# Linear-attention stage: the bias row added by a one-row matmul per tile in a block of its own, instead of by VectorE passes over X

### What does this kernel compute?

```python
def _L1_attn_ref(x, Wq, bq, Wk, bk, Wv, bv, gamma):
    EPS = 1e-06
    def _l2_norm(t):
        inv = 1.0 / jnp.linalg.norm(t, ord=2, axis=-2)
        return t * inv[:, None, :]
    B, C, L = x.shape
    Q = x @ Wq.T + bq
    K = x @ Wk.T + bk
    V = x @ Wv.T + bv
    Q = jnp.transpose(_l2_norm(Q), (0, 2, 1))
    K = _l2_norm(K)
    tailor_sum = 1.0 / (L + jnp.einsum('bnc,bc->bn', Q, jnp.sum(K, axis=-1) + EPS))
    value_sum = jnp.sum(V, axis=-1)[:, :, None]
    matrix = jnp.einsum('bmn,bcn->bmc', K, V)
    matrix_sum = value_sum + jnp.einsum('bnm,bmc->bcn', Q, matrix)
    weight_value = matrix_sum * tailor_sum[:, None, :]
    return x + gamma * weight_value

# in reference():
x = x + _L1_attn_ref(_layernorm(x, axis=-1), L1_attn_Wq, L1_attn_bq, ...)
```

### Which lines change?

The spread tile bvw and its semaphores go. The matmul for r takes bv itself (one column) and makes a single row, which VectorE copies from PSUM to SBUF (rrow). The block then ends, and a second block does the products: for each of the 16 tiles TensorE runs xn M and, accumulated into the same PSUM region, a matmul of a one-row tile of ones with rrow. VectorE adds each chunk of products to X and makes no bias passes. `k.end_norm()` only moves two Python counters.

```diff
-        bvw = sb("bvw", [P, P])
+        rrow = sb("rrow", [1, P])
@@
-        s_bv, s_M, s_xb = sem("bv_spread"), sem("M"), sem("x_plus_bias")
@@ @block.tensor
-                pe.wait_ge(s_bv, 1)
-                nc.tensor.matmul(bank[5][:, 0:P], bvw[:], H[:], start=True, stop=True).then_inc(s_m, 1)
-                pe.wait_ge(s_M, 1)
-                for c in range(C):
-                    if c >= 2:
-                        pe.wait_ge(s_x, c - 1)
-                    for i in range(CT):
-                        a = (c * CT + i) * P
-                        last = nc.tensor.matmul(bank[c % 2][:, i * P:(i + 1) * P], k.xnT[:, a:a + P], M[:], start=True,
-                                                stop=True)
-                    last.then_inc(s_o, 1)
+                nc.tensor.matmul(bank[5][0:1, 0:P], bv[:], H[:], start=True, stop=True).then_inc(s_m, 1)
@@ @block.vector
-                v.tensor_scalar(bvw[:], k.ones[:], bv[:], None, ALU.mult).then_inc(s_bv, 1)
@@
-                v.tensor_tensor(M[:], bank[4][:, 0:P], k.ident[:], ALU.add).then_inc(s_M, 1)
-                tiles_of = lambda c: k.X[:, c * CT:(c + 1) * CT, :]
-
-                def add_bias(c):
-                    v.tensor_tensor(tiles_of(c), tiles_of(c), bank[5][:, None, 0:P].to_broadcast([P, CT, P]), ALU.add)\
-                        .then_inc(s_xb, 1)
-
-                add_bias(0)
+                v.tensor_tensor(M[:], bank[4][:, 0:P], k.ident[:], ALU.add)
+                v.tensor_copy(rrow[:], bank[5][0:1, 0:P])
+        k.end_norm()
+        with nc.Block() as block:
+            @block.tensor
+            def _(pe):
                 for c in range(C):
-                    if c + 1 < C:
-                        add_bias(c + 1)
+                    if c >= 2:
+                        pe.wait_ge(s_x, c - 1)
+                    for i in range(CT):
+                        dst = bank[c % 2][:, i * P:(i + 1) * P]
+                        a = (c * CT + i) * P
+                        nc.tensor.matmul(dst, k.xnT[:, a:a + P], M[:], start=True, stop=False)
+                        last = nc.tensor.matmul(dst, k.ones[0:1, :], rrow[:], start=False, stop=True)
+                    last.then_inc(s_o, 1)
+
+            @block.vector
+            def _(dve):
+                for c in range(C):
                     dve.wait_ge(s_o, c + 1)
-                    dve.wait_ge(s_xb, c + 1)
-                    v.tensor_tensor(tiles_of(c), bank[c % 2][:].rearrange("p (i d) -> p i d", i=CT), tiles_of(c), ALU.add)\
+                    xt = k.X[:, c * CT:(c + 1) * CT, :]
+                    nc.vector.tensor_tensor(xt, bank[c % 2][:].rearrange("p (i d) -> p i d", i=CT), xt, ALU.add)\
                         .then_inc(s_x, 1)
-        k.end_norm()
```

### What did one profiled run look like?

How to read it: one execution, slowest core, us unless ns; L and a number is a source line. 1 busy time by engine, 2 the same in 40 slices (tenths; PEclk the granted TensorE clock), 3 DMA queues, 4 the chain that set the end, 5 groups by cost and what they waited for, 6 DMA issues and landing times. The chain is left out here.

```text
span 1464.3 us, 25132 instructions
## 1 busy us (share of the span) xinstructions
PE 1114.7 (76%) x8340; PEld 716.0 (49%) x8349; DVE 888.1 (61%) x2937; ACT 692.5 (47%) x1261; POOL 560.4 (38%) x712
## 2 busy tenths in 40 slices
PE   8876777776168653099926999859973899879999
PEld 3322222345168543099924777634332677644545
DVE  3599999974355456256558888743654787750110
ACT  2785556642034301032226888627644788632221
POOL 6288878841634314534334322020007655100000
PEclk9899999997579865599967999969985999989999
DMA  2995000004121205111120000020000000020000
GB/s 58 185 212 99 0 0 1 0 1 130 46 61 58 94 8 194 46 48 45 34 81 1 2 2 2 3 45 1 0 1 9 2 2 3 2 83 0 14 0 15
DMA packets 80455, 58.31 MB, mean 40 GB/s; under 512 B 14043, under 2 KB 69221, under 8 KB 80326
## 3 DMA queue, kind: packets, MB, share of 16 engines
q1 hardware_dynamic: 74630, 45.20, 13.9%
q0 software_dynamic: 4544, 9.38, 1.8%
q10 hardware_dynamic: 1152, 2.10, 0.4%
HBM read 28.13 MB, written 28.52 MB: 39 GB/s over the span
## 5 line engine op out<-in xcount | busy, mean ns | idle before, releaser
L653 PE MATMUL bank<-hC,ident 128*128 128x512 f32 x256 | 135.0, 652 | 45.7 <-POOL hC L912 43.7
L912 POOL TENSOR_TENSOR hC<-h,Cs 128x1024 f32<-128x1024 f32 x64 | 150.8, 2356 | 46.6 <-DVE h L824 46.3
L824 DVE TENSOR_TENSOR_SCAN h<-bank,state,dBx 128x512 f32<-128x512 f32 x128 | 157.3, 1270 | 3.6 <-POOL dBx L905 1.5
L1116 POOL DMA_INDIRECT moe_answers<-moe_yw,moe_xg x78 | 83.8, 1075 | 133.8 <-DVE moe_yw L1386 77.5
L2221 DVE CUSTOM_DVE_ANT_0 decay_below<-bank,decay_q_mask 128x256 bf16<-128x256 f32 x256 | 97.5, 419 | 19.4 <-PE bank L2034 18.6
L2221 DVE CUSTOM_DVE_ANT_0 window_below<-bank,window_q_mask 128x192 bf16<-128x192 f32 x256 | 80.5, 353 | 39.6 <-PE bank L2034 37.9
L653 PEld LDWEIGHTS bank<-hC,ident 128*128 128x128 f32 x256 | 47.1, 201 | 108.2 <-POOL hC L912 67.7
L741 ACT ACTIVATE bank<-dt,A 128x512 f32<-128x512 f32 x128 | 83.3, 684 | 26.4 <-DVE h L824 25.2
L2161 ACT ACTIVATE decay_pb<-bank 128x512 f32<-128x512 f32 x128 | 76.2, 598 | 33.9 <-PE bank L2049 33.2
L1228 PE MATMUL bank<-moe_xgT,moe_wac 128*128 128x128 f32 x624 | 85.5, 282 | 6.5 <-issue 4.1
L1243 PE MATMUL bank<-moe_wd,moe_hT 128*128 x624 | 82.4, 276 | 6.4 <-ACT moe_hT L1148 3.8
(11 more groups left out here) (460 smaller groups left out, 2848.0 us busy)
## 6 DMA issues: line engine op xcount, KB each, us to landing
moe_slots<-blank SPq DMA_DIRECT2D x16, 1040.0 KB, 16.1
moe_xg<-moe_slots SPq DMA_DIRECT2D x78, 65.0 KB, 1.9
moe_wa<-in_moe_w SPq DMA_DIRECT2D x2, 2048.0 KB
moe_back<-moe_answers SPq DMA_DIRECT2D x8, 256.0 KB, 5.2
moe_back<-moe_answers ACTq DMA_DIRECT2D x8, 256.0 KB, 5.9
moe_wu<-in_moe_wu SPq DMA_DIRECT2D x1, 2048.0 KB
deep_w<-in_deep_w SPq DMA_DIRECT2D x3, 512.0 KB, 5.2
moe_answers<-moe_yw,moe_xg POOLq DMA_INDIRECT x78
```

Source lines behind the costliest of these rows:

```text
L653: last = nc.tensor.matmul(sum_bank(hh)[:], k.ident[:], hC[:, u % 2, hh, :], start=(n == 0), stop=(n == NS - 1))
L824: v.tensor_tensor_scan(h[:, u % 2, hh, :], decay_bank(u, hh)[:], dBx[:, u % 2, hh, :], state[:, n, hh:hh + 1], ALU.mult, ALU.add).then_inc ...
L912: g.tensor_tensor(hC[:, u % 2], h[:, u % 2], Cs[:, u % 2, None, :].to_broadcast([P, H, CW]), ALU.mult).then_inc(q_hC, 1)
L1116: nc.gpsimd.indirect_dma_start(answers, bass.IndirectOffsetOnAxis(index, 0), yw[:, i % NY, :], None)\
```

### What were the times without the change?

| | |
|---|---|
| time, median of 3 runs | 1466.08 us |
| profiled execution, its own time | 1465.98 us |
| its span in the trace | 1464.3 us |
| TensorE busy, mean granted clock | 1114.7 us (76%), 0.886 |
| VectorE busy | 888.1 us (61%) |
| ScalarE busy | 692.5 us (47%) |
| GpSimd busy | 560.4 us (38%) |

### What did the forecast say?

TensorE's 64 records were to bound the product stage: 1.6 + 7.0 us, then a last addition of 0.69, ending 4.1 us later, or 5.3 with a delayed clock; taken as +4.8 us, giving 1470.9 us, range 1468.6 to 1473.4.

### What happened to the run time?

Slower: a run takes 1.4% more time than it did.

The changed kernel takes 1488.01 us (median of 4 runs, 1487.58 to 1490.20), against 1467.31 us of the kernel before in the same comparison: a ratio of 1.0141, 95% interval 1.0121 to 1.0162. It is slower by about 20.7 us, where 4.8 us were forecast. The profiled execution took 1485.52 us, with a span of 1483.8 us.

What follows compares the result with a forecast made beforehand.

Steps and rivals of the forecast that it cites:

- a one-row matmul costs as much as a 128-row one: In the product stage: a pair of records with one row of weights took 0.79 us, the 128-row pair 0.80.
- TensorE would become the bound: Product stage: TensorE has 64 records instead of 32 and replaces VectorE as the bound, ending 4.1 or 5.3 us later.
- TensorE's 64 records (two to a matmul) run at the pace that 32 ran at: Product stage: 0.121 us a record at full clock, 0.264 at half, both read from the old stream.
- The 0.264 us a record at the low clock: Half-clock pace in the products, from 545.57 to 547.68 for 8 records.
- the clock rises 3.8 us after TensorE sets out: Products: clock rises at the same moment as before; 6 records at half clock, 58 at full, stage 4.1 us later.
- the pause: New pause of about 1 us before the products; if it delays the clock's rise, 14 records are slow, stage 5.3 us later.
- its two cases of the clock: Clock rises in the products on time, stage ends 4.1 us later, or delayed by the pause, 5.3 us later.
- the block's end costs about 0.4 us: Ahead of the products: estimated as half of the 0.83 us idle at the next part's start.
- VectorE's four passes go and the rest shifts: VectorE loses four bias passes of about 0.68 us each; all that follows the stage shifts with its end.

Runs made afterwards that it cites:

- the kernel with the gathered one-row matmuls: Changed kernel with one one-row matmul of 512 columns per chunk opening the bank, four product matmuls accumulating onto it: 1479.73 us, ratio 1.0071.

### Why was the prediction wrong?

The cause of the slowdown: the one-row bias matmuls are interleaved with the 128-row products. Each of the 31 changes between 128 rows and one row costs 0.297 us at 1.2 GHz, and the granted clock, which in the kernel before rose during the products, stays at 0.50 (1.2 GHz) for the whole stage. With the bias matmuls merely padded with zero rows to 128 the stretch from the first product to the last addition shrinks from 23.92 to 10.52 us, and the whole kernel from 1488.01 us (beside 1467.31 of the kernel before) to 1472.04 us (beside 1469.87, a ratio of 1.0012).

Taken apart run by run, the 17.98 us that the stretch gained are:

| step | stretch, us | difference, us |
|---|---|---|
| kernel before | 5.94 | |
| its products in a block of their own | 6.22 | 0.28 |
| bias on TensorE by 16 matmuls of 128 rows, no VectorE bias passes | 10.52 | 4.30 |
| one row in every matmul: no steps, clock stays at 0.5 | 14.72 | 4.20 |
| one-row and 128-row matmuls in turn (the change) | 23.92 | 9.20 |

The order matters for the last two, as a change of rows costs less at the full clock. The trace of the kernel with the gathered one-row matmuls shows that, ahead of this stage, at a granted clock of 1.00 (columns: start, length, engine, line, operation; then the busy time of PE, PEld, DVE, ACT and POOL in a stretch, the granted clock, DMA share, GB/s):

```profile
535.91 0.46 PE L1491 MATMUL bank<-lin_r,ones 1*128 1x128 f32 x2
536.30 0.49 PE L1492 MATMUL bank<-lin_TQ,lin_wqk 128*128 128x128 f32 x2
536.72 0.48 PE L1493 MATMUL bank<-lin_bqk,lin_r 1*128 1x128 f32 x2
```

```profile
536.00:537.00 1.00, 1.00 (x7) 0.76 (x7) 0.23 (x2) 0.00 (x0) 0.55 (x1) 1.00 0.00 0
```

The matmul of 128 rows between two one-row ones takes 0.42 us from start to start. Without changes, in the padded kernel at the full clock, it is 0.22 to 0.23 us. So a change costs nearly 0.2 us there. Counted in that order the 31 changes would be about 6 us of the last 13.40 us and the low clock about 7.4, an estimate from these rows.

- The prediction said: a one-row matmul costs as much as a 128-row one. Right for the matmul by itself, and that TensorE would become the bound was right too. All one-row, a matmul came every 0.43 us at 1.2 GHz, as with 128 rows. The Trainium skill, page "TensorE: Matmul & The Clock Gate", section "LDWEIGHTS (loading the stationary operand)", says that a weight load's time goes by its columns, not its rows; the trace agrees, the pair of loads takes 0.50 us with 1 row and with 128.

- The prediction said: TensorE's 64 records (two to a matmul) run at the pace that 32 ran at. This is the step that failed first. I compared lengths of records, 0.79 against 0.80 us, and took the pace from the old stream, in which the size never changes. The kernel before already showed the price, in starts and not in lengths. In its timeline a 128-row matmul at 536.99, itself behind a one-row one, is followed by a one-row matmul at 537.71, 0.72 us later, with the weight load's gap beside it:

```profile
536.99 0.80 PE L1493 MATMUL bank<-lin_TQ,lin_wqk 128*128 128x128 f32 x2
537.71 0.50 PEld L1494 LDWEIGHTS bank<-lin_bqk,lin_r 1*128 1x128 f32 x2 [0.23 <-issue]
```

  These are the same 0.72 and 0.23 us that the changed kernel then shows at every one of its 31 changes: 9.20 us in all, for which the prediction had nothing. It isn't any change of the row count that costs this. With the bias matmul padded to 96 rows there was no gap (0.42 us a matmul), with 64 rows the full gap (0.72). The Trainium skill, page "TensorEngine Tiling (Array Packing)", sections "Available Configurations" and "Key Properties", lists divisions of the array by 32, 64 and 128 rows, and says that changing the tiling mode drains TensorE. The runs with 64 and 96 rows agree with that; that the 0.297 us are this drain is argued, since no trace names the mode.

  The pace itself was off the other way. The 0.264 us a record at the low clock were the time from the first product matmul to VectorE's first addition, divided by the 8 records of a chunk, and so held the wait for the last result. In the streams without changes a record took 0.213 us at that clock (0.43 us a matmul).

- The prediction said: the clock rises 3.8 us after TensorE sets out, or that long after the pause. Wrong. The granted clock was 0.50 throughout the 24 us of the stretch. I had taken it that a TensorE which the profile calls busy gets its clock. A stream of one-row matmuls without any gap, busy 4.00 of 4.00 us, stayed at 0.50 for 14 us; the same stream with 128 rows was at 1.00 after 5 us. That difference is 4.20 us of the stretch. The doubled matmuls, with VectorE's bias passes gone, added 4.30 us: for 32 matmuls whose rows don't change, the prediction's sum was about right (9.5 to 10.7 us for the stretch, by its two cases of the clock; 10.52 measured with 128 rows in all). The kernel before had a sign of this too, in an earlier stage with 8-row matmuls:

```profile
60.35 4.54 PE L543 MATMUL bank<-lr,dtw 8*128 8x512 f32 x8
```

```profile
63.00:64.00 1.00, 1.00 (x3) 0.29 (x1) 0.97 (x3) 1.00 (x2) 0.00 (x0) 0.53 1.23 202
```

  TensorE was busy without a pause, and the clock, 1.00 until then, fell to 0.50 at about 63.1 us. It doesn't fall there in every trace: in that of the changed kernel it is still 1.00 from 64 to 65 us, when the same matmuls are over.

- The prediction said: the block's end costs about 0.4 us. About right, and small: alone in the kernel before it added 0.26 us ahead of the first product and 0.5 us to the stage, and the total stayed the same, ratio 1.0000 (0.9984 to 1.0015).

- The prediction said: VectorE's four passes go and the rest shifts. Right. VectorE then idles 5.09 or 5.10 us ahead of each of three additions, so what was taken from it bought nothing. Behind the stage the two traces have the same length, 911.8 and 912.0 us.

### What carries over to other kernels?

Read a matmul's price from start to start in a stream like the one that is planned, not from its length. A small "issue" gap at the weight load where the rows change is a sign to look for, but not the price: the gap was 0.22 or 0.23 us where a change cost 0.297. If a one-row bias has to be added on TensorE, pad it with zero rows to the full size, or gather the one-row matmuls, and expect a thin stream to keep the low clock (from the first product to the last addition 23.92 us in turn, 16.79 gathered, 10.52 padded to 128 rows). Here four VectorE passes of 0.68 us, half hidden, gave a shorter stretch than all of these (5.94 us); in the total the padded form is hardly apart from them, ratio 1.0012 (1.0000 to 1.0025).

### What did the runs show of the hardware that I had not expected?

- A change between a 128-row matmul and one of 64 rows or of one row costs about 0.3 us at 1.2 GHz, between 128 and 96 rows nothing that shows (0.42 us a matmul, against 0.43 with 128). Between 128 rows and one it costs nearly 0.2 us at the full clock (0.42 us a matmul against 0.22 to 0.23).
- TensorE at 100% busy need not get the 2.4 GHz level: with one row in every matmul the granted clock stayed at 0.50 for 14 us, and with 64 rows and 128 rows in turn for 24 us. With 96 or 128 rows in every second matmul and 128 in the others it rose 5 to 6.5 us after the first product.
